# A ring of products by batch tiles, attention scores in a bank of their own, and a softmax cut into pieces over two engines

**Trace summary.** The page is one execution under the profiler, slowest core; times in us unless marked ns, Lnnn a source line. Parts: engine busy times, 40 slices in busy tenths (PEclk is TensorE's granted clock), DMA queues, the critical chain, the costliest instruction groups (busy, mean ns, idle before and its releaser), DMA issues.

```text
span 2123.5 us, 34710 instructions
## 1 busy us (share of the span) xinstructions
PE 1776.2 (84%) x10436; PEld 1467.2 (69%) x10436; DVE 1674.7 (79%) x6380; ACT 848.0 (40%) x2025; POOL 1334.9 (63%) x1163
## 2 busy tenths in 40 slices
PE   0488888889798999999999999999999999987021
PEld 0254555555565999889999999989999887664011
DVE  5588788788885447995499869969996997977977
ACT  3343434435442555545555555455455540000000
POOL 7746555656650898988799989869998970000000
PEclk9789999999999999999999999999999999999555
DMA  6567765655551346874278758758886897988976
GB/s 186 154 190 239 208 177 160 172 159 157 154 152 47 104 147 227 283 253 146 76 256 284 259 193 285 245 176 265 271 266 208 296 322 293 373 316 280 399 274 262
DMA packets 142630, 473.24 MB, mean 223 GB/s; under 512 B 21798, under 2 KB 22095, under 8 KB 142314
## 3 DMA queue, kind: packets, MB, share of 16 engines
q1 hardware_dynamic: 123242, 409.55, 57.4%
q0 software_dynamic: 19200, 61.47, 10.4%
HBM read 470.93 MB, written 0.00 MB: 222 GB/s over the span
## 4 chain that ended last, share of the span: by engine, by line
PE 49%; DVE 25%; issue 14%; DMA 6%; POOL 4%; ACT 3%; SPq 0%; DVEq 0%; POOLq 0%; ACTq 0%
PE ps L1167 15%; PE ps L1156 13%; DVE le L727 8%; PE ps L1160 6%; DVE full L706 6%; PE ps L1130 6%; DVE junkv L596 5%; DMA w<-in_w 5%; PE ps L999 2%; PE ps L1027 2%; PE ps L1095 2%; POOL crossL L567 2%; DVE w7L L715 2%; POOL x L557 1%; DVE full L700 1%
## 5 line engine op out<-in xcount | busy, mean ns | idle before, releaser
L567 POOL TENSOR_TENSOR crossL<-full,crossH 128x512 fp32r<-128x512 f32 (+1 forms) x536 | 654.4, 1240 | 171.2 <-ACT crossH L910 164.9
L706 DVE SCALAR_TENSOR_TENSOR full<-ps,gate,wins 128x512 f32<-128x512 f32 (+3 forms) x894 | 505.4, 569 | 253.1 <-PE ps L1130 150.0
L727 DVE SCALAR_TENSOR_TENSOR le<-le,ps 128x300 f32<-128x300 f32 x1600 | 656.7, 456 | 16.4 <-PE ps L1075 16.4
L1156 PE MATMUL ps<-w7H,crossH 128*128 128x300 f32 x1966 | 561.7, 304 | 18.3 <-DVE w7L L715 16.6
L1167 PE MATMUL ps<-w,full 128*128 128x300 f32 x1748 | 548.6, 439 | 16.5 <-DMA w<-in_w 16.2
L1156 PE MATMUL ps<-w7L,crossH 128*128 128x300 f32 x1966 | 555.8, 300 | 0.0
L910 ACT ACTIVATE crossH<-full 128x512 fp32r<-128x512 f32 (+1 forms) x536 | 319.7, 597 | 454.3 <-DVE full L706 366.9
L1130 PE MATMUL ps<-hT,pick 128*128 128x512 f32 (+3 forms) x1059 | 411.4, 394 | 81.0 <-DVE full L706 66.3
L557 POOL DMA_INDIRECT x<-in_table,idx x400 | 392.3, 981 | 125.9 <-issue 114.6
L1156 PEld LDWEIGHTS ps<-w7H,crossH 128*128 128x128 f32 x1966 | 369.7, 188 | 32.8 <-DVE w7L L715 23.5
L1156 PEld LDWEIGHTS ps<-w7L,crossH 128*128 128x128 f32 x1966 | 370.8, 189 | 14.7
(11 more groups left out here) (100 smaller groups left out, 929.6 us busy)
## 6 DMA issues: line engine op xcount, KB each, us to landing
le<-in_le SPq DMA_DIRECT2D x320, 750.0 KB, 4.6
w<-in_w SPq DMA_DIRECT2D x513, 300.0 KB
x<-in_table,idx POOLq DMA_INDIRECT x400, 3.3
stage<-in_pick SPq DMA_DIRECT2D x1, 1438.0 KB, 6.0
w<-in_w SPq DMA_DIRECT2D x2, 703.1 KB
h<-in_vi SPq DMA_DIRECT2D x1, 710.0 KB, 4.8
h<-in_vj SPq DMA_DIRECT2D x1, 710.0 KB, 6.6
wt<-in_wt SPq DMA_DIRECT2D x1, 512.0 KB
```

What stands on the lines that cost most here:

```text
L567: nc.gpsimd.tensor_tensor(crossL[:, p % NH, 0:n], full[:, p % NF, 0:n], crossH[:, p % NH, 0:n].bitcast(f32), ALU.subtract).then_inc(low, 1)
L706: last = nc.vector.scalar_tensor_tensor(full[:, p % NF, cols(n, w)].rearrange("p (t b) -> p t b", b=P), ps[:, ABANK + p % 2, cols(n, w)].r ...
L727: last = nc.vector.scalar_tensor_tensor(le[:, c % ZR, k % ZK, :], le[:, c % ZR, k % ZK, :], 1.0, ps[:, OUT8, 0:EMB], ALU.mult, ALU.mult, a ...
L1156: nc.tensor.matmul(ps[:, ACC + SLOT[t], 0:EMB], crossH[:, s % NH, cols(n, 1)], w, start=False, stop=False)
```

**Starting point.**

| | before |
|---|---|
| time, median of 3 runs (lowest, highest) | 2123.12 us (2114.89, 2123.4) |
| profiled execution: its time / its span | 2125.27 us / 2123.5 us |
| TensorE matmul busy | 1776.2 us, 84% |
| VectorE busy | 1674.7 us, 79% |
| GpSimd busy | 1334.9 us, 63% |
| ScalarE busy | 848.0 us, 40% |
| HBM read | 470.93 MB, 222 GB/s |

**Task.**

```
e = stack of 50 table rows per sample        # (1024, 50, 300), gathered by ids
def _attn_pool(x, mask, w_a, b_a, w_b):      # T = 8
    score = exp((x @ w_a + b_a) @ w_b); score = where(mask == 0, PAD, score)
    p = softmax(score, axis=1)
    return einsum('bne,bn->be', x, p[..., 0])
mask = sign(sum(abs(x), axis=2))[..., None]
q1, q2 = _attn_pool(x, mask, w1, b1, w2), _attn_pool(x, mask, w3, b3, w4)
h = concatenate([q1, q2], axis=1) @ w5 + b5  # (B, 300)
f6 = h @ w6 + b6
cross = h[:, iu] * h[:, ju] * g              # 44850 pairs i < j, g from v @ v.T
f7 = cross @ w7 + b7                         # (B, 44850) @ (44850, 300)
out8 = concatenate([f6, f7], axis=1) @ w8 + b8
z = einsum('bu,bku->bk', out8, label_embedding)      # 200 keys of 300 per sample
# then [z, dense_ctx] through the top layers 216 -> 512 -> 256 -> 1
```

**Patch.** The products go into a ring of 24 blocks of one batch tile each (FULL_AT) in place of six blocks of four. Consecutive steps with few tiles share one PSUM bank of spread rows (BUNCH), and are issued AHEAD steps ahead by their number of tiles. The attention's pooling bank moves from an accumulator's bank to the one of `out8`, and the `out8` of tiles whose accumulator has no successor goes to that accumulator's bank. The softmax of half tile n - 1 is cut into pieces that run beside the steps of half tile n: VectorE keeps maxima in four stages, ScalarE takes the moves between partitions (`swap`), the subtraction of the maximum (the bias of the exponential) and the large spread of the weights. JOIN, FROM, BESIDE and Z_RATE, the sizes of the static plan, have new values.

```diff
-JOIN = [0, 127, 218, 305, 407, 491, 599, 669]
+JOIN = [0, 125, 225, 318, 387, 503, 596, 685]
-FROM = 305
-LA = 6
+FROM = 332
+AHEAD = {1: 16, 2: 10, 3: 6, 4: 6}
+AHEAD_IN = 5
+LEFT_AHEAD = 5
+LA = max(AHEAD.values())
-Z_RATE = {4: 2.4, 3: 2.3, 2: 2.1, 1: 0.9, 0: 5.0}
+Z_RATE = {4: 2.7, 3: 1.7, 2: 2.4, 1: 1.7, 0: 5.0}
-ATT_STEPS = 16
+ATT_STEPS = 13
+SWAPS = 3
+STAGES, WEIGHED, POOL_FROM = 4, 4, 8
-BESIDE = {2: 32, 3: 36, 4: 36, 5: 29, 6: 22, 7: 20, 8: 18, 9: 23, 10: 15, 11: 11,
-          12: 12, 13: 11, 14: 17, 15: 11, 16: 8, 17: 15}
+BESIDE = {2: 32, 3: 37, 4: 36, 5: 31, 6: 22, 7: 18, 8: 20, 9: 24, 10: 19, 11: 17,
+          12: 18, 13: 14, 14: 14, 15: 13, 16: 13, 17: 15}
-ACC, POOLED, ABANK, OUT8, MISC = 0, 3, 4, 6, 7
+ACC, ABANK, OUT8, POOLED, MISC = 0, 4, 6, 6, 7
...
+OUT_BANK = [OUT8 if t in BEFORE.values() else ACC + SLOT[t] for t in range(BT)]
...
+FULL_AT, FULL_FREE = [], []
+at_, holder_ = 0, [None] * (NF * NS)
+for s_ in range(NSTEP):
+    n_ = len(active(s_))
+    at_ = at_ if at_ + n_ <= NF * NS else 0
+    FULL_AT.append(at_)
+    FULL_FREE.append(max([h for h in holder_[at_:at_ + n_] if h is not None], default=None))
+    holder_[at_:at_ + n_] = [s_] * n_
+    at_ += n_
+
+
+BUNCH, BUNCH_OF = [], []
+for s_ in range(NSTEP):
+    if not BUNCH or active(s_) != active(s_ - 1) or (len(BUNCH[-1]) + 1) * len(active(s_)) > NS:
+        BUNCH.append([])
+    BUNCH[-1].append(s_)
+    BUNCH_OF.append(len(BUNCH) - 1)
+
+
+ISSUE, MADE_AT = [], {}
+for bunch_ in BUNCH:
+    free_ = [FULL_FREE[p] + 2 for p in bunch_ if FULL_FREE[p] is not None]
+
+    come_ = [j - AHEAD_IN for j in JOIN if 0 < j <= bunch_[0]]
+    at_ = max([bunch_[0] - AHEAD[len(active(bunch_[0]))], ISSUE[-1] if ISSUE else -LA] + free_ + come_)
+    ISSUE += [at_] * len(bunch_)
+    MADE_AT.setdefault(at_, []).extend(bunch_)
...
-    return r % (4 if len(active(PAIR_BEGIN[SPLIT_PAIRS[r]])) == NS else 4) != 0
+    return r % (4 if len(active(PAIR_BEGIN[SPLIT_PAIRS[r]])) == NS else 2) != 0
...
     s, t, done, credit = 0, 0, 0, 0.0
     zend = {}
     while t < BT:
-        if t not in fin and s >= END[t] + 1 and (t == 0 or s > zend[t - 1]):
-            a = place(("fin", t, 0), s)
-            fin[t] = a + 2
+        a = len(fin)
+        if a < BT and s >= END[a] + 1 and (a == 0 or s > fin[a - 1]) and (
+                a == 0 or OUT_BANK[a] != OUT8 or s > zend.get(a - 1, s)):
+            fin[a] = place(("fin", a, 0), s) + 2
         if t in fin and s > fin[t]:
...
 def maxima(n, stage):                # before: one piece, def maxima(n)
+                if stage == 0:
+                    dve.wait_ge(abs_done, (n + 1) * XT)
+                    nc.vector.tensor_scalar(iszero[:, :], absum[:, :], 0.0, None, ALU.is_equal).then_inc(att_step, 1)
+                    dve.wait_ge(att_step, done + 1)
+                    dve.wait_ge(es_done, n + 1)
+                    nc.vector.nop(nofuse=True)
+                    for head in range(2):
+                        last = nc.vector.copy_predicated(es[:, head, :], iszero[:, :], padrow[:, :])
+                    last.then_inc(att_step, 1)
+                    dve.wait_ge(att_step, done + 2)
+                    nc.vector.reduce_max(mx[:, :, :], rest, AX.X).then_inc(att_step, 1)
+                elif stage == 1:
+                    dve.wait_ge(swap_step, n * SWAPS + 1)
+                    nc.vector.tensor_tensor(lone[:, :], lone[:, :], es[:, :, 0], ALU.max).then_inc(att_step, 1)
+                    dve.wait_ge(att_step, done + 4)
+                    lv = lone[:, :]
+                    lv = bass.AP(lv.tensor, lv.offset, [lv.ap[0], [1, 2], [0, PARTS]])
+                    nc.vector.copy_predicated(lone_at[:, :, :], mask[:, :, :], lv).then_inc(att_step, 1)
+                    dve.wait_ge(att_step, done + 5)
+                    nc.vector.tensor_tensor(mx[:, :, :], mx[:, :, :], lone_at[:, :, :], ALU.max).then_inc(att_step, 1)
+                elif stage == 2:
+                    dve.wait_ge(swap_step, n * SWAPS + 2)
+                    nc.vector.tensor_tensor(mx[:, :, :], mx[:, :, :], mxo[:, :, :], ALU.max).then_inc(att_step, 1)
+                else:
+                    dve.wait_ge(swap_step, n * SWAPS + 3)
+                    nc.vector.tensor_tensor(mx[:, :, :], mx[:, :, :], mxo[:, :, :], ALU.max).then_inc(att_step, 1)
+                    dve.wait_ge(att_step, done + 8)
+                    nc.vector.stream_shuffle(mxo[:, :, :], mx[:, :, :], [a ^ PSAM for a in range(32)]
+                                             ).then_inc(att_step, 1)
+                    dve.wait_ge(att_step, done + 9)
+                    nc.vector.tensor_tensor(mx[:, :, :], mx[:, :, :], mxo[:, :, :], ALU.max).then_inc(att_step, 1)
+                    dve.wait_ge(att_step, done + 10)
+                    nc.vector.tensor_scalar(negmax[:, :, :], mx[:, :, :], -1.0, None, ALU.mult).then_inc(att_step, 1)
+                    dve.wait_ge(att_step, done + 11)
+                    nc.vector.copy_predicated(neg_at[:, :, :], mask[:, :, :], negmax[:, :, :]).then_inc(att_step, 1)
+                    dve.wait_ge(att_step, done + 12)
+                    nc.vector.reduce_max(neg_lone[:, :], neg_at[:, :, :], AX.X).then_inc(att_step, 1)
...
-                dve.wait_ge(spread_i, p + 1)
-                if p >= NF:
-                    if is_split(p - NF):
-                        dve.wait_ge(low, split_steps(p - NF))
+                dve.wait_ge(spread_i, BUNCH[BUNCH_OF[p]][-1] + 1)
+                if FULL_FREE[p] is not None:
+                    if is_split(FULL_FREE[p]):
+                        dve.wait_ge(low, split_steps(FULL_FREE[p]))
                     else:
-                        dve.wait_ge(summed, p - NF + 1)
+                        dve.wait_ge(summed, FULL_FREE[p] + 1)
...
             for s in range(-LA, LOOPS):
-                if s + LA < NSTEP:
-                    products(s + LA)
+                for p in MADE_AT.get(s, ()):
+                    products(p)
                 for r, m in enumerate(SPLIT_PAIRS):
                     if PAIR_BEGIN[m] - 2 == s and not on_pool(r):
                         low_weights(r)
                 if beside(s):
                     n, i, size = beside(s)
+                    if 2 <= n - 1 < 2 * BT:
+                        if i < STAGES:
+                            maxima(n - 1, i)
+                        if i == WEIGHED:
+                            spread(n - 1)
+                    if 2 <= n - 2 < 2 * BT and i == 0:
+                        reciprocal(n - 2)
                     if n < 2 * BT:
-                        if i < size - 2:
-                            scores(n, share(XT, size - 2, i))
-                        if i == size - 3:
-                            maxima(n)
-                    if i == size - 1 and 2 < n <= 2 * BT:
-                        reciprocal(n - 1)
-                    if n < 2 * BT and i == size - 1:
-                        spread(n)
+                        scores(n, share(XT, size, i))
...
+            def swap(n, stage):
+
+                done = n * ATT_STEPS
+                if stage == 0:
+                    act.wait_ge(att_step, done + 2)
+                    nc.scalar.activation(lone[0:HALF, :], es[HALF:P, :, 0], ACT.Copy)
+                    last = nc.scalar.activation(lone[HALF:P, :], es[0:HALF, :, 0], ACT.Copy)
+                elif stage == 1:
+                    act.wait_ge(att_step, done + 6)
+                    nc.scalar.activation(mxo[0:HALF, :, :], mx[HALF:P, :, :], ACT.Copy)
+                    last = nc.scalar.activation(mxo[HALF:P, :, :], mx[0:HALF, :, :], ACT.Copy)
+                else:
+                    act.wait_ge(att_step, done + 7)
+                    for a in range(4):
+                        b = a ^ 1
+                        last = nc.scalar.activation(mxo[32 * a:32 * (a + 1), :, :], mx[32 * b:32 * (b + 1), :, :],
+                                                    ACT.Copy)
+                last.then_inc(swap_step, 1)
+
             def exp_weights(n):
+
                 act.wait_ge(att_step, (n + 1) * ATT_STEPS)
                 if n > 0:
-                    act.wait_ge(pm_done, n * 2)
-                nc.scalar.activation(ew[:, :, :], es[:, :, :], ACT.Exp).then_inc(ew_done, 1)
+                    act.wait_ge(lone_done, n)
+                    act.wait_ge(pm_done, n)
+                for head in range(2):
+                    for j in range(PARTS):
+                        nc.scalar.activation(ew[:, head, 1 + j:XT:PARTS], es[:, head, 1 + j:XT:PARTS], ACT.Exp,
+                                             bias=negmax[:, head, j:j + 1])
+                    last = nc.scalar.activation(ew[:, head, 0:1], es[:, head, 0:1], ACT.Exp,
+                                                bias=neg_lone[:, head:head + 1])
+                last.then_inc(ew_done, 1)
+
+            def spread(n, samples):
+
+                if samples[0] == 0:
+                    act.wait_ge(ew_done, n + 1)
+                    if n > 0:
```

(116 more changed lines are left out.)

30 lines of the change are left out of this document (14 added, 16 removed).

**Effect.** The edit saved 4.9% of the run time.

The changed kernel takes 2014.1 us (median of 4 runs, 2008.57 to 2024.43) against 2121.1 us, a ratio of 0.951 (95% interval 0.946 to 0.955): about 107 us faster. The profiled execution took 2012.46 us, with a span of 2010.7 us.

The account below looks back on a forecast made before the run. It took TensorE and VectorE stopping one another until 710 us, TensorE until 1810 us, and VectorE's last key dots after 1950 us as limits; 2123 - 50 + 6 - 18 = 2061 us, range 2015 to 2105 us.

Parts of the forecast that it names:

- the softmax: 110 to 710 us: cutting the chain and issuing products up to 16 steps ahead returns about 50 of 73 us of TensorE waits.
- the end of the kernel: After 1950 us: fewer key dots behind the last product, partly offset by denser one-tile steps; net some 18 us gained.
- The middle: 710 to 1810 us: TensorE busy 1072 of 1100 us, 28 us idle, as many products per tile; no gain.
- The 6 us for more steps: Sixteen more steps in the plan cost sixteen more spreading matmuls, some 6 us lost.
- 43 us for 81 fewer dots behind the last product: After the last product: about 264 key dots left instead of 345, at 456 + 79 ns each, 43 us gained.
- 25 us given back in the one-tile steps: One-tile steps, 89 instead of 70, take 1.7 dots each, making VectorE the limit; about 25 us lost.
- The strongest way to a slower kernel: Beside the last scores: ScalarE's spread and swaps add 5 to 6 us per 14 half tiles; about 2140 us, slower 0.06.

**Why the prediction was right in direction and too small.**

The forecast was 2061 us, about 60 us less than before, with 2015 to 2105 us as its range; measured were 2014.1 us, 107 us less, just past the low end. Of its four terms, the softmax and the end of the kernel had the right sign. The middle, put at nothing, gave 34 us, most of the 47 us by which the forecast was too high. The 6 us for more steps were not seen.

The main cause of the outcome is that the softmax no longer runs as one chain. Put back into one chain in a single step, with everything else of the change kept, the kernel took 2056.7 us, 43 us more. Next come the middle of the kernel, most of all the steps that three batch tiles share, and the end of the kernel. Below, a tile-step is one batch tile in one step, and step 355 is the end of the first batch tile.

**The softmax in pieces: about the right size, half of the reason wrong.** The forecast took 73 us of TensorE's waits for products between 110 and 700 us and expected 50 back. By step 355 the changed kernel is 60 us ahead, about 44 to 50 at equal work. The waits for products fell from 72.8 to 5.2 us. But the forecast also named issuing products up to 16 steps ahead, several in one bank. With this undone and the pieces kept, the kernel took 2005.4 us, not slower at all; and with the chain put back, 16 steps of lookahead and 6 gave nearly the same (2056.7 and 2050.6 us). A deeper list of products does not help when the chain also holds back other work in the same engine's list: there TensorE waited 31.9 us, six times, for ScalarE's copies of transposed blocks that stood behind the chain. That wait is not the one of the kernel before, which was for products. The runs show what one chain costs the changed kernel; a chain with its moves still on VectorE was not put back, nor were the pieces tried with the moves left there, so what the other engine for the moves and the spread adds is open. The Trainium skill, "Perfetto Trace Analysis", section "Optimizing Scalar/DVE Operations", says that where the scalar or vector engine is not saturated but causes bubbles on others, "breaking up instructions may allow work to be completed sooner". The trace agrees, for a chain of instructions: VectorE was busy 482 of 600 us there, and the cut brought 43 us, although ScalarE's busy time in that stretch grew from 249 to 353 us.

**The middle, "no gain": wrong, by 34 us.** This is the step that failed. The forecast took "TensorE is busy 1072 of 1100 us" as proof that nothing was to be had, as an average over steps that three tiles share and steps that four share. By TensorE's own time, three-tile steps fell from 0.576 to 0.530 us per tile-step, which is 27 us over 588 tile-steps, and four-tile steps from 0.509 to 0.498, which is 13 us over 1204. (The two make more than 34, since the changed plan has more of the dearer three-tile steps.) In a three-tile step TensorE has a quarter less to do. Yet before, VectorE had nearly the same number of key dots there as in a four-tile step (2.3 against 2.4), and GpSimd made three of four low halves of `w7` in either. The change gives three-tile steps 1.7 dots, four-tile steps 2.7, and in three-tile steps every second low half to VectorE instead of every fourth. TensorE's largest wait of the middle, 16.6 us for low halves that VectorE made, went down to 0.3.

With the old dot rates put back in the changed kernel, the three-tile steps rose to 0.579, as slow as before, and the middle took 32 us more. With GpSimd's old share they rose to 0.558. The third part is the second factor of the left-over steps, in which ScalarE has to copy that factor before VectorE can multiply. Made late again, it cost 39 us (2052.7 us in all), with 0.562 in three-tile and 0.510 in four-tile steps; yet that factor made early in the kernel before won nothing (2129.9 us). So it is a thing that the faster kernel needs and the slower one could do without. The three losses, 32, 19 and 32 us between the ends of tiles 0 and 5, are more than the 34 us won there, so they overlap and cannot be added up. Why the late factor costs the changed kernel 39 us is not settled: VectorE waited 77.0 us for the copy there and 54.7 in the kernel before, but a run that changes the factor's timing together with the old dot rates was not made.

A part of these 34 us hides in busy time. Between the ends of tiles 0 and 5 TensorE idled 27.1 us before and 6.1 us after, 21 us less. The rest is busy time that an average cannot tell from useful time, since the ends of matmuls are modelled.

**Sixteen more steps, "some 6 us": not seen.** The matmuls that spread feature rows are 1079 instead of 1059, with less busy time in all, 350.4 us instead of 411.4. No run isolates the added steps.

**The end: right sign, made of other terms.** The forecast was 43 us for 81 fewer dots behind the last product and 25 us given back in the one-tile steps, net 18. Measured was a net of 27 at equal tile-steps. Counted at the last sum, 248 dots are left instead of 347, and that stretch is 54.2 us shorter; 20 us come back before it (27 at equal tile-steps). The number of dots was too low and their price too high, and that the product of the two is close is luck. A dot was priced at 456 + 79 = 535 ns, the sum of two means, but in the pure tail of both kernels a dot starts every 388 ns. So 99 dots are 38 us. The other 16 us were in no term: before, two dots in that tail start 16.9 us apart, the last of tile 6 and the first of tile 7, and VectorE idles 16.4 us between them. The page before shows it in front of L727, put down to the matmul of `out8`. By the code, `out8` of tile 7 needed the bank that tile 6's dots still read. After, the last tiles have banks of their own, and behind the last sum no two dots start more than 0.4 us apart. No run isolates the bank, so its 16 us are read from the two traces alone.

The reason for the 25 us given back was also not the one that the traces show. The forecast made VectorE the limit of the one-tile steps. But from the end of tile 5 to the last sum VectorE was busy 208 of 235 us, and TensorE waited 29.2 us for loads of `w7` where it had waited 16.2, while the core moved 364 GB/s instead of 317. That the moved dots are worth nothing by themselves is shown by the run with the old rates: 28 us lost after the last sum, 33 us won before it, with that wait at 18.2 us.

**The strongest way to a slower kernel** was a new wait of 5 to 6 us per half tile on ScalarE's work. It exists, but at 14.6 us in all, in five waits of at most 4.1 us. With the chain in one piece ScalarE's work would have cost more: TensorE waited 31.9 us for it in that run.

**What to carry to other kernels.**

A chain of tiny dependent operations costs more than its own time: everything behind it in each engine's list waits, so cut it and lay the pieces between other work before making the lookahead deeper. Judge a busy stretch by its kinds of steps, not by its average: where the main engine's work per step shrinks by a quarter and a helper's does not, the helper can set the pace of those steps. A wait that disappears from one row is only won if it does not come back in another, and a part that wins nothing alone may still be needed by the faster kernel.

**What the runs showed of the hardware.**

Two figures in a group's row cannot simply be added: a VectorE multiply with an accumulator (mean 456 ns) and the read of that accumulator (mean 79 ns) repeat every 388 ns when they run back to back, in the tails of both kernels. The page's own busy figures point the same way: 650.5 and 125.5 us for 1600 dots are 485 ns a dot, not 535.

ScalarE's tiny moves are slower than VectorE's: medians of 203 to 207 ns for copies of 64x2, 64x8 and 32x8 against 163 to 167 ns. The kernel that moved them gained all the same.

TensorE's granted clock from 110 to 710 us rose from 0.93 of full speed to 0.96, and to 0.99 with pieces and the short lookahead, while its idle time between 110 and 700 us fell from 81.5 to 41.9 and 36.3 us. With the chain in one step it was 0.95 and 0.94, with 69.0 and 65.4 us idle. So with fewer pauses it spent less time at the lower of its two levels (1.2 and 2.4 GHz).
